# A row of maxima carried as the 97th column of the normalised tile's transposes

## The edit

`XN` gets a 97th column in each half, and `join_max` writes the negated maxima of the next chunk into that of the first half instead of a tile of their own. For the chunks 1 to 6 of an image, the row for chunk j+1 is no longer transposed by itself: the transposes of `XN`'s first half take 97 columns, so that the row comes out on partition 96 of bank 7, and ScalarE copies it from there, after key tile 27 instead of 17. The rows of chunk 0 and chunk 1 keep transposes of their own.

```diff
@@ -80,7 +80,6 @@
         V = sb("V", [P, NT, G])
         QC = sb("QC", [P, FIRST * P], F32R)
         MP = sb("MP", [P, FIRST, QT])
-        NM = sb("NM", [P, TC])
         PE_ = sb("PE_", [P, PS_SLOTS, CH])
         PVS = sb("PVS", [P, CH])
         XR = sb("XR", [P, TC, C])
@@ -92,7 +91,7 @@
         TMP = sb("TMP", [P, 6, TC])
         nmr = sb("nmr", [P, TC])
         rstd = sb("rstd", [P, TC])
-        XN = sb("XN", [P, TC, C])
+        XN = sb("XN", [P, TC, 2, HC + 1])
         WSUM = sb("WSUM", [P, C])
         NWS = sb("NWS", [P, TC])
         GX = sb("GX", [P, NT])
@@ -413,7 +412,7 @@
 
                     act.wait_ge(rstd_ready, b * NCH + j + 2)
                     act.wait_ge(xnt_done, b * (2 * NCH) + j * 2 + 2)
-                nc.scalar.activation(XN[:, t, :], X1[:, bass.ds(j * TC + t, 1), :].rearrange("p a c -> p (a c)"),
+                nc.scalar.activation(XN[:, t, :, 0:HC], X1[:, bass.ds(j * TC + t, 1), :].rearrange("p a (k c) -> p (a k) c", k=2),
                                      ACT.Identity, bias=nmr[:, t:t + 1], scale=rstd[:, t:t + 1]).then_inc(xn_ready, 1)
 
             def turn(b, n):
@@ -442,8 +441,14 @@
 
             def maximum_row(b, j):
 
-                act.wait_ge(mrow_done, b * NCH + j + 1)
-                nc.scalar.activation(QA[0:1, bass.ds(j * CH, CH)], PS[0:1, row_bank(j), :], ACT.Copy).then_inc(qm_ready, 1)
+                if isinstance(j, int):
+                    act.wait_ge(mrow_done, b * 2 + j + 1)
+                    row = PS[0:1, row_bank(j), :]
+                else:
+
+                    act.wait_ge(xnt_done, b * (2 * NCH) + j * 2 - 1)
+                    row = PS[HC:HC + 1, 7, :]
+                nc.scalar.activation(QA[0:1, bass.ds(j * CH, CH)], row, ACT.Copy).then_inc(qm_ready, 1)
 
             def attend(b, j, with_max, with_out):
                 for t in range(NT):
@@ -457,9 +462,11 @@
                             copy_sums(b, j - 1)
                         if t in (19, 21, 23, 25):
                             normalise(b, j - 1, (t - 19) // 2)
+                        if t == 27 and with_max:
+                            maximum_row(b, j + 1)
                         if t in (27, 31):
                             copy_xnt(b, j - 1, 0 if t == 27 else 1)
-                    if with_max and t == 17:
+                    elif t == 17:
                         maximum_row(b, j + 1)
 
             def attention(b):
@@ -568,7 +575,7 @@
             def join_max(b, j, units):
 
                 dve.wait_ge(max_done, b * PAIRS + units + 2)
-                nc.vector.tensor_reduce(NM[:, :], MP[:, 0:TC, :], AX.X, ALU.max, negate=True).then_inc(nm_ready, 1)
+                nc.vector.tensor_reduce(XN[:, :, 0, HC], MP[:, 0:TC, :], AX.X, ALU.max, negate=True).then_inc(nm_ready, 1)
 
             def add_layer0(b, j, h):
 
@@ -853,7 +860,7 @@
             def maximum_row(b, j):
                 pe.wait_ge(nm_ready, b * NCH + j + 1)
                 for t in range(TC):
-                    ins = nc.tensor.transpose(PS[0:1, row_bank(j), t * P:(t + 1) * P], NM[:, t:t + 1], ident[:, :])
+                    ins = nc.tensor.transpose(PS[0:1, row_bank(j), t * P:(t + 1) * P], XN[:, t, 0, HC:HC + 1], ident[:, :])
                 ins.then_inc(mrow_done, 1)
 
             def output_projection(b, j, h):
@@ -869,20 +876,18 @@
                                            WO[:, :], start=True, stop=True)
                 ins.then_inc(o_done, 1)
 
-            def transpose_xn(b, j, k):
+            def transpose_xn(b, j, k, rows=HC):
 
                 if k == 0:
                     pe.wait_ge(x1_ready, b * (2 * NCH) + j * 2 + 4)
-                    if isinstance(j, int):
-
-                        pe.wait_ge(qm_ready, b * NCH + NCH)
-                    else:
-                        pe.wait_ge(qm_ready, b * NCH + j + 3)
+                    if rows > HC:
+                        pe.wait_ge(nm_ready, b * NCH + j + 3)
+                        carry(pe)
                     pe.wait_ge(xn_ready, b * NT + j * TC + (TC + 1))
                 else:
                     pe.wait_ge(xnt_a, b * (2 * NCH) + j * 2 + 1)
                 for t in range(TC):
-                    ins = nc.tensor.transpose(PS[0:HC, 7, t * P:(t + 1) * P], XN[:, t, k * HC:(k + 1) * HC], ident[:, :])
+                    ins = nc.tensor.transpose(PS[0:rows, 7, t * P:(t + 1) * P], XN[:, t, k, 0:rows], ident[:, :])
                 ins.then_inc(xnt_done, 1)
 
             def sums_quad(b, j, q):
@@ -932,17 +937,14 @@
                                 output_projection(b, j - 1, q - 1)
                             if q == 4:
                                 maxima(2 * q + 1)
-                            if q == 4 and units:
-                                if with_out:
-
-                                    pe.wait_ge(x1_ready, b * (2 * NCH) + j * 2 + 2)
+                            if q == 4 and not with_out:
                                 maximum_row(b, j + 1)
                             if with_out and q == 7:
                                 transpose_xn(b, j - 1, 1)
                             if q != 4:
                                 maxima(2 * q + 1)
                     if with_out and q == 6:
-                        transpose_xn(b, j - 1, 0)
+                        transpose_xn(b, j - 1, 0, HC + 1 if units else HC)
                     if q >= 1:
                         sums_quad(b, j, q - 1)
                     elif with_out:
```

## What the kernel has to compute

```python
# layer 0, L = 64 * 64, DQK = DV = 24
q, k, v = x @ w_q, x @ w_k, x @ w_v
beta = softmax(q @ k.T, axis=-1)
x = gamma * ((beta @ v) @ w_o) + x
# layer 1
xn = (x - mean) / sqrt(var + 1e-5) * norm_w + norm_b
dir_idx = argmax(selector(gradients of xn.mean(-1)))
h = conv3(fc1(scan(xn, dir_idx)))
x = x + fc2(gelu(h))
```

## Baseline

| | |
|---|---|
| time, median of 3 runs (lowest to highest) | 2879.11 us (2878.68 to 2890.2) |
| the profiled execution's own time | 2883.45 us |
| its span in the profile | 2881.5 us |
| TensorE (PE) busy | 2690.3 us, 93% |
| weight loads (PEld) busy | 1508.9 us, 52% |
| VectorE (DVE) busy | 1922.3 us, 67% |
| ScalarE (ACT) busy | 1902.0 us, 66% |
| GpSimd (POOL) busy | 405.6 us, 14% |
| mean granted TensorE clock | 0.961 |

### Its profile

How to read it: one execution, slowest core, us unless ns; L and a number is a source line. 1 busy time by engine, 2 the same in 40 slices (tenths; PEclk the granted TensorE clock), 3 DMA queues, 4 the chain that set the end, 5 groups by cost and what they waited for, 6 DMA issues and landing times. The chain is left out here.

```text
span 2881.5 us, 48405 instructions
## 1 busy us (share of the span) xinstructions
PE 2690.3 (93%) x12860; PEld 1508.9 (52%) x12860; DVE 1922.3 (67%) x3021; ACT 1902.0 (66%) x3324; POOL 405.6 (14%) x1356
## 2 busy tenths in 40 slices
PE   6999899998999989999889998999999999999978
PEld 3454465544655446554565545655456554555536
DVE  5786486755777467783777846777476874777725
ACT  3577656775567755777557775577755777567755
POOL 0022100221012200112001220012200222002210
PEclk8899899999999999999999999999999999999989
DMA  3000311012110121001210012100211002110001
GB/s 96 23 25 16 84 37 32 25 31 68 43 32 20 30 70 47 27 21 39 63 44 27 25 45 57 45 22 25 69 37 43 26 18 78 29 42 26 22 6 44
DMA packets 140966, 112.31 MB, mean 39 GB/s; under 512 B 9546, under 2 KB 135466, under 8 KB 140810
## 3 DMA queue, kind: packets, MB, share of 16 engines
q1 hardware_dynamic: 140810, 110.35, 13.2%
HBM read 51.60 MB, written 25.17 MB: 27 GB/s over the span
## 5 line engine op out<-in xcount | busy, mean ns | idle before, releaser
L566 DVE TENSOR_REDUCE MP<-PS 128x1 f32<-128x1024 f32 (+1 forms) x1024 | 1218.0, 1218 | 451.5 <-PE PS L844 451.5
L454 ACT ACTIVATE PE_<-PS 128x512 f32<-128x512 f32 x2048 | 1104.8, 594 | 407.4 <-PE PS L927 399.3
L927 PE MATMUL PS<-QA,KA 128*128 (+1 forms) x2048 | 737.9, 441 | 20.3 <-ACT PE_ L454 13.5
L844 PE MATMUL PS<-KA,QC 128*128 128x512 f32 (+1 forms) x2048 | 668.6, 433 | 14.4 <-issue 11.6
L927 PEld LDWEIGHTS PS<-QA,KA 128*128 128x128 f32 x2048 | 350.8, 191 | 556.6 <-ACT PE_ L454 472.4
L899 PE MATMUL PS<-PE_,V 128*32 128x512 f32 x4096 | 549.9, 609 | 0.2
L844 PEld LDWEIGHTS PS<-KA,QC 128*128 128x128 f32 x2048 | 383.9, 195 | 123.7 <-issue 43.7
L1025 PE MATMUL PS<-XNT,W 96*128 (+1 forms) x768 | 363.9, 626 | 19.8 <-issue 19.8
L329 POOL TENSOR_TENSOR TMP<-ST 128x4 f32<-128x4 f32 x192 | 35.9, 203 | 2042.2 <-DVE ST L600 2042.2
L1054 PE MATMUL PS<-W,T 128*128 128x192 f32 x1536 | 284.0, 339 | 39.2 <-DVE X L731 26.9
L1054 PEld LDWEIGHTS PS<-W,T 128*128 128x128 f32 x1536 | 265.3, 198 | 63.1 <-ACT T L491 55.1
(11 more groups left out here) (89 smaller groups left out, 1699.8 us busy)
## 6 DMA issues: line engine op xcount, KB each, us to landing
XL<-in_x SPq DMA_DIRECT2D x64, 384.0 KB, 3.7
XR<-in_x SPq DMA_DIRECT2D x64, 384.0 KB, 3.2
out_x<-X SPq DMA_DIRECT2D x64, 384.0 KB, 2.6
QC<-QA SPq DMA_DIRECT2D x208, 64.0 KB, 1.8
QA<-QA SPq DMA_DIRECT2D x64, 128.0 KB, 2.4
KA<-KA SPq DMA_DIRECT2D x64, 128.0 KB, 2.4
QC<-QA SPq DMA_DIRECT2D x8, 384.0 KB, 3.0
W<-in_fc SPq DMA_DIRECT2D x2, 288.0 KB
```

Of the source, the lines that this page charges most:

```text
L454: nc.scalar.activation(PE_[:, t % PS_SLOTS, :], PS[:, score_bank(j, t), :], ACT.Exp).then_inc(exp_done, 1)
L566: nc.vector.tensor_reduce(where, PS[:, bank:bank + 2, :], AX.XY, ALU.max).then_inc(max_done, 1)
L844: ins = nc.tensor.matmul(PS[:, bank + h, :], QC[:, slot * P:(slot + 1) * P], keys, start=True, stop=True)
L927: nc.tensor.matmul(PS[:, score_bank(j, t), :], KA[:, t * P:(t + 1) * P], QA[:, bass.ds(j * CH, CH)], start=True, stop=True).then_inc(s2_do ...
```

## Timing with the edit

About level: a run takes 0.39% less time than it did.

The kernel after takes 2871.85 us (median of 8 runs, 2867.23 to 2875.0) against 2881.31 us of the kernel before (8 runs): the ratio is 0.9961 with a 95% interval of 0.9949 to 0.9973. That is faster by 0.4%, where 0.7% was forecast, and the time lies just above the forecast range, which ended at 2870 us. For the experiments the kernel before was run 22 times more, with a median of 2878.56 us; their ratios are to those runs.

What follows compares the result with a forecast made beforehand. TensorE, busy for all 28.00 us of a loop stretch, was taken to bound the kernel; 48 rows x 0.40 us gave 19 us off, with carrying at nothing, hence 2860 us, range 2851 to 2870.

Steps and rivals of the forecast that it cites:

- The direction: Whole kernel: faster by over 0.5% at chance 0.80, within 0.5% at 0.15, slower at 0.05.
- the mechanism in the loop over query chunks: Loop over query chunks: TensorE sets the pace, so work leaving its queue leaves the time unless a new wait appears.
- the number of places where the row costs time: Chunks 1 to 6 of each of 8 images: the row's cost is saved 48 times, 19 us in all.
- the cost of carrying it: Transposes of XN's first half: 97th column adds little; the extra semaphore instruction on TensorE costs nothing to 0.06 us.
- The price of one row: Middle of a chunk on TensorE: the row costs 0.40 us, from stretches of 3.09 us without and 3.49 with it.
- The strongest way to the other side: ScalarE's two copies delay second transposes or last scores about 0.7 us in 48 chunks: 34 us in, about 2894; slower: 0.05.

Runs made afterwards that it cites:

- run 22: Not a label but a count: the unchanged kernel before, run 22 times more for the experiments; median 2878.56 us.

## Looking back

### Why the prediction was wrong

The direction held, and so did the mechanism in the loop over query chunks. But two terms of the sum were mis-sized: the number of places where the row costs time, and the cost of carrying it. The gain came out at about six tenths of the forecast by the ratio (0.39% against 0.66%), and at half of it by the medians (9.5 us against 19).

**Main cause of the measured gain.** In the loop over query chunks TensorE is busy without a break. There, four one-column transposes per chunk left its queue. The stretch that held them went from 3.491 to 3.101 us, 0.390 less. With these transposes alone put back, and everything else as changed, the stretch was 3.490 again, the loop's chunk went from 27.313 to 27.661, and the kernel took 2882.76 us, 1.0012 of the kernel before (2878.56 in the runs made with it). That ScalarE's copy had moved was not the source: it stayed moved in that run.

**The price of one row.** The prediction took 0.40 us from the difference of two stretches of the timeline. That was right in the loop, where 0.390 was measured.

**How often it is paid.** The prediction multiplied the 0.40 us by 48, for chunks 1 to 6 of 8 images. This step failed. Chunk 6 took 25.254 us before and 25.271 after, and 25.284 with the row put back. At the row's old place TensorE waits there 0.46 us for ScalarE's exponentials in the kernel after, and in the kernel before the row stood in that time. Only the 40 loop chunks gain, so 8 x 0.40 = 3.2 us of the forecast were never there. The profile row on which the count rested, with TensorE busy for all 28.00 us of a stretch, came from a loop chunk, and was carried over to a chunk in whose second half no score matmuls for later maxima are left to fill the queue.

**What the carrying costs.** The prediction let the 97th column and the extra semaphore instruction go at nothing, or at most 0.06 us for the latter, a bound for which it gave no row. In the sum both stood at nothing. This step failed too: the stretch with the carrying transposes grew by 0.088 us in each loop chunk, 3.5 us in all. In the kernel after without the extra instruction and the wait in front of it, the stretch was 0.053 shorter; in the kernel after with 96 columns instead of 97, 0.039. Together they account for the whole. The column's part is a weight load, the instruction that brings a matmul's stationary operand into TensorE. These rows give the four loads of one group of transposes, before and after (min/median/max in ns):

```profile
L885 PEld LDWEIGHTS PS<-ident,XN x4: 124/126/127, 870.0 to 870.3; 128*96 128x96 f32 x4
```

```profile
L890 PEld LDWEIGHTS PS<-ident,XN x4: 161/164/164, 863.3 to 863.6; 128*97 128x97 f32 x4
```

One column more made a load 38 ns longer; all 192 loads of 97 columns in the kernel after took 160 to 164 ns. One such load shows in the time: the second transpose of a group started 0.151 us behind the first before and 0.183 after, and 0.147 with 96 columns put back, while the third followed the second by 0.109 us in all three. The Trainium skill, in "TensorE: Matmul & The Clock Gate", section on LDWEIGHTS, has a load's time grow in proportion to its columns; by that, 126 ns would become about 127, an estimate. The trace does not agree from 96 to 97 columns of these transposes, and the measurement decides.

**The sum.** 40 x (0.390 - 0.088) = 12.1 us, which is also the difference of the loop chunks summed over the two traces (1104.65 and 1092.53). Against the 2881.31 us of before that is 0.42%, inside the measured interval of 0.27% to 0.51%. The prediction stood on a time before of 2879.11 us from three runs, where eight gave 2881.31 and 22 later ones 2878.56. The median of the same kernel moves by up to 3 us between sets of runs, so this is not counted as a cause, and the gain in the total is known no better than that.

**The strongest way to the other side** was that two copies in a row on ScalarE would hold up TensorE's second transposes of a chunk. They did not: the stretch with these transposes took 3.491 us before and 3.493 after.

**What the two profiles can't be used for.** Their spans differ by 16.2 us, more than the loop's 12.1. Another 5.9 us lie in chunk 7, the last of an image, whose transposes the change leaves as they were; the last section shows what they are. About 2 us go the other way, most of them in the stages between the attention of two images.

### What to carry to other kernels

A row's price on the busiest engine has to be multiplied by the number of places where that engine really has no wait: look at the first and last rounds of a loop in the timeline, where work runs out, before counting them with the rest. Riding along on an instruction that exists already is not free either; a 97th column, with its longer weight load, and one semaphore instruction more in a full queue together gave back 0.09 of 0.39 us here. A wait that another wait already implies can be left out, and with it the instruction that was needed to hold it.

### What the runs showed of the hardware

The weight loads that the change lengthened had been short ones. Other loads of the kernel before, at one column, 32, 96 and 128:

```profile
L856 PEld LDWEIGHTS PS<-ident,NM x8: 82/83/84, 862.5 to 890.6; 128*1 128x1 f32 x8
L899 PEld LDWEIGHTS PS<-PE_,V x88: 106/108/110, 860.3 to 894.6; 128*32 128x32 f32 x88
L821 PEld LDWEIGHTS PS<-XTC,WQKV x256: 159/163/166, 24.0 to 2450.4; 96*96 96x96 f32 x128
L927 PEld LDWEIGHTS PS<-QA,KA x41: 186/187/192, 859.8 to 894.1; 128*128 128x128 f32 x41
```

From 83 ns at one column to 187 at 128 is 0.82 ns a column. On that line 32 columns would take 108 ns and 96 columns 161, close to the 108 and the 163 that were measured. The 97-column load of a transpose, with 164, lies on it too; the 96-column load of a transpose, with 126, lies well below it, as does the 128-column load of another transpose in the kernel before, over 32 partitions, with 137. So the 97th column did not meet a step that all loads have: the transposes lost a shorter load that they had at 96 columns. What makes those loads shorter is not shown by any run here.

Chunk 7 has two lengths from image to image of one execution: from the first to the last start of its groups of weighted sums 18.0 to 18.1 us, or 19.3 to 19.6. In every image TensorE is idle for 1.34 to 1.44 us before the first transposes there, waiting for ScalarE. The kernel before, in one image:

```profile
1003.08 0.81 PE L885 MATMUL PS<-ident,XN 128*96 128x128 f32 x4 [1.34 <-ACT XN L416]
1003.82 1.94 PE L899 MATMUL PS<-PE_,V 128*32 128x512 f32 x8
```

and the kernel after:

```profile
995.58 0.64 PE L890 MATMUL PS<-ident,XN 128*96 128x128 f32 x4 [1.34 <-ACT XN L415]
996.15 1.06 PE L904 MATMUL PS<-PE_,V 128*32 128x512 f32 x8
```

The same eight matmuls take 1.94 us or 1.06. The granted clock (the number behind the busy times) from there on was, in the kernel before and in the kernel after:

```profile
1003.00:1006.00 3.00, 2.92 (x13) 0.92 (x14) 0.00 (x0) 1.52 (x4) 1.82 (x1) 0.57 0.00 0
```

```profile
995.50:998.00 2.50, 2.42 (x17) 1.25 (x18) 0.00 (x0) 1.78 (x5) 1.82 (x1) 1.00 0.00 0
```

A mean of 0.57 is for most of the stretch the lower of the two levels, 1.2 GHz, and 1.00 is 2.4 GHz. The idle time ahead is the same in both, so it alone does not decide. The long form came in 6 of 8 images of the kernel before, in 2 of the kernel after, in 5 with the row put back, in 5 without the extra semaphore instruction and in 6 with 96 columns. It costs about 1.5 us an image, so up to 12 us an execution, as much as the change gained. What decides it is left open; each count is of one execution. That the change has a hand in it is not shown, since variants of the changed kernel have it about as often as the kernel before.
